# Moving the query's normalisation to earlier slots of a step, and the copies of the turned rows to ScalarE

## The diff under test

The query's moments move from slot 9 to slot 3 of a step, its root on GpSimd from slot 11 to slot 4, its row pass from slot 13 to slot 6. The copies of the turned rows out of `ps_m` (`x_t` in slot 2, `f_t` in slots 6 and 20) go from VectorE to ScalarE, and TensorE waits for them on ScalarE's semaphore.

```diff
 SMALL = {
-    FIRST: {0: "v", 2: "v", 4: "v", ...
-    MID: {0: "v", 1: "v", 2: "v", 3: "v", 4: "v", 5: "a", 6: "v", ...
-    LAST: {0: "v", 1: "v", 3: "v", 5: "a", 6: "v", ... 20: "v", ...
+    FIRST: {0: "v", 2: "a", 4: "v", ...
+    MID: {0: "v", 1: "v", 2: "a", 3: "v", 4: "v", 5: "a", 6: "a", ...
+    LAST: {0: "v", 1: "v", 3: "v", 5: "a", 6: "a", ... 20: "a", ...
 # GpSimd
-                if j == 11 and s + 1 < STEPS - 1:
+                if j == 4 and s + 1 < STEPS - 1:
                     root(0, s + 2)
 # TensorE, before the queries of slot 4; likewise for 6 and 20
-                pe.wait_ge(small_out_v, small_count(kind, s, 2, "v"))
+                pe.wait_ge(small_out_a, small_count(kind, s, 2, "a"))
 # ScalarE, take()
+            elif j in (2, 6, 20):
+                act.activation((x_t if j == 2 else f_t)[:, :], ps_m[:, 0:128], ACT.Copy).then_inc(small_out_a, 1)
 # VectorE, take()
-            if j in (2, 6, 20):
-                dve.wait_ge(small, small_count(kind, s, j))
-                dve.tensor_copy((x_t if j == 2 else f_t)[:, :], ps_m[:, 0:128]).then_inc(small_out_v, 1)
 # VectorE, body()
-                if j == 9 and s + 1 < STEPS - 1:
+                if j == 3 and s + 1 < STEPS - 1:
                     moments_of(0, x_all[:, (s + 2) % B, :])
-                if j == 13 and s + 1 < STEPS - 1:
+                if j == 6 and s + 1 < STEPS - 1:
                     dve.wait_ge(sd_ready[0], s + 2)
                     normalise(0, x_all[:, (s + 2) % B, :], x_n, xn_ready)
```

More of the change, by code:

```diff
@@ L43 @@
 SMALL = {
-    FIRST: {0: "v", 2: "v", 4: "v", 5: "a", 7: "a", 8: "v", 9: "a", 11: "a", 12: "v", 13: "a", 15: "a"},
-    MID: {0: "v", 1: "v", 2: "v", 3: "v", 4: "v", 5: "a", 6: "v", 7: "a", 8: "v", 9: "a", 10: "a",
+    FIRST: {0: "v", 2: "a", 4: "v", 5: "a", 7: "a", 8: "v", 9: "a", 11: "a", 12: "v", 13: "a", 15: "a"},
+    MID: {0: "v", 1: "v", 2: "a", 3: "v", 4: "v", 5: "a", 6: "a", 7: "a", 8: "v", 9: "a", 10: "a",
           11: "a", 12: "v", 13: "a", 14: "v", 15: "a"},
-    LAST: {0: "v", 1: "v", 3: "v", 5: "a", 6: "v", 7: "a", 9: "a", 10: "a", 11: "a", 13: "a", 14: "v",
-           15: "a", 17: "v", 19: "v", 20: "v", 21: "a", 22: "v"},
+    LAST: {0: "v", 1: "v", 3: "v", 5: "a", 6: "a", 7: "a", 9: "a", 10: "a", 11: "a", 13: "a", 14: "v",
+           15: "a", 17: "v", 19: "v", 20: "a", 21: "a", 22: "v"},
 }
@@ L460, in small_product @@
                 pe.wait_ge(ffn_in, 48 * ((s - 1 + (j == 21)) // B + 1))
-                pe.wait_ge(small_out_v, small_count(kind, s, 6 if j == 10 else 20, "v"))
+                pe.wait_ge(small_out_a, small_count(kind, s, 6 if j == 10 else 20, "a"))
                 for c in range(FC):
@@ L641, in take @@
         def take(kind, s, j):
-            if j in (2, 6, 20):
-                dve.wait_ge(small, small_count(kind, s, j))
-                dve.tensor_copy((x_t if j == 2 else f_t)[:, :], ps_m[:, 0:128]).then_inc(small_out_v, 1)
-            elif j in (14, 22):
+            if j in (14, 22):
                 dve.wait_ge(small, small_count(kind, s, j))
```

## The computation

```python
def _norm(x):
    m = jnp.mean(x, axis=-1, keepdims=True)
    s = jnp.sqrt(jnp.mean((x - m) ** 2, axis=-1, keepdims=True))
    return (x - m) / (s + EPS)

# _attention(x, src, dist, bias, ...)
q = jnp.einsum('bfd,dnh->bfnh', x, Wq) * H ** (-0.5)
hbias = jax.nn.relu(dist[..., None] @ Wth + bth)      # 32 hidden units per entry
qs_bias = (hbias @ Wto + bto)[..., 0]                 # 128 x 2048 per sample
logits = jnp.einsum('btnh,bfnh->bnft', k, q) + bias + qs_bias[:, None]
w = jax.nn.softmax(logits, axis=-1)
out = jnp.einsum('bnft,btnh->bfnh', w, v)
# a layer
x = x + _attention(_norm(x), ...)
x = x + jax.nn.relu(_norm(x) @ Wf1 + bf1) @ Wf2 + bf2
```

## Where the time went without the edit

| | before |
|---|---|
| time, median of 3 runs (us) | 2204.45 (2194.79 to 2207.74) |
| the profiled execution: time, span (us) | 2199.02, 2197.2 |
| busy over the span: PE, DVE, ACT, POOL (us) | 1962.5, 1938.9, 1777.6, 1778.8 |
| busy from 700 to 1100 us: PE, DVE, ACT, POOL (us) | 370.68, 386.55, 355.29, 368.53 |
| share of the DMA engines in that stretch | 0.91 |
| 300 to 1900 us: ACT L503 waits for DVE L600 (us) | 147.5 |
| 300 to 1900 us: DVE L637 waits for PE L381 (us) | 23.0 |
| 300 to 1900 us: PE L404 waits for DMA of probs_t (us) | 25.0 |

### One profiled run, no edit

The page is one execution under the profiler, slowest core; times in us unless marked ns, Lnnn a source line. Parts: engine busy times, 40 slices in busy tenths (PEclk is TensorE's granted clock), DMA queues, the critical chain, the costliest instruction groups (busy, mean ns, idle before and its releaser), DMA issues. The chain is left out here.

```text
span 2197.2 us, 34414 instructions
## 1 busy us (share of the span) xinstructions
PE 1962.5 (89%) x12305; PEld 1295.9 (59%) x12305; DVE 1938.9 (88%) x2911; ACT 1777.6 (81%) x1721; POOL 1778.8 (81%) x1025
## 2 busy tenths in 40 slices
PE   3769899999999999999999999989998999987779
PEld 3745555565656565655655565656565656655567
DVE  6989999999999999999999999999999999842541
ACT  5879888998989898988998898989898889742343
POOL 3438989999999889998999899989899898996200
PEclk8679999999999999999999999999999999998789
DMA  6739898999999989989898989999898989886300
GB/s 209 275 108 172 153 185 165 182 167 196 173 183 182 173 174 162 188 168 185 161 195 159 189 164 182 168 179 185 171 193 161 187 140 175 154 163 116 87 1 6
DMA packets 1100894, 359.03 MB, mean 163 GB/s; under 512 B 1075310, under 2 KB 1087284, under 8 KB 1092404
## 3 DMA queue, kind: packets, MB, share of 16 engines
q1 hardware_dynamic: 1096316, 356.61, 81.9%
q10 hardware_dynamic: 4408, 0.22, 0.1%
HBM read 75.47 MB, written 12.85 MB: 40 GB/s over the span
## 5 line engine op out<-in xcount | busy, mean ns | idle before, releaser
L503 ACT ACTIVATE unit<-side,gw_all 128x2048 f32<-128x2048 f32 x480 | 1003.1, 2090 | 169.1 <-DVE ps_g L600 165.9
L293 POOL TENSOR_TENSOR part<-probs,part 128x1024 f16<-128x1024 f32 x512 | 1111.3, 2192 | 20.7 <-DMA probs_t<-part 1.7
L600 DVE SCALAR_TENSOR_TENSOR ps_g<-unit,gw_all,ps_g 128x1536 f32<-128x1536 f32 x450 | 937.0, 2082 | 0.0
L404 PE MATMUL ps_u<-probs_t,ctx_h 128*128 128x256 f16 x6144 | 759.6, 274 | 47.8 <-DMA probs_t<-part 47.6
L381 PE MATMUL ps_s<-ctx_t,q_t 128*128 128x512 f16 x2976 | 730.2, 382 | 62.7 <-DVE tops L638 60.4
L404 PEld LDWEIGHTS ps_u<-probs_t,ctx_h 128*128 128x128 f16 x6144 | 598.8, 98 | 239.2 <-issue 78.7
L638 DVE CUSTOM_DVE_ANT_0 probs<-ps_s,bias 128x1024 f32<-128x1024 f32 x496 | 605.2, 1220 | 32.8 <-issue 24.7
L284 POOL CAST part<-probs 128x2048 f16<-128x2048 f32 x256 | 484.4, 1892 | 123.0 <-ACT probs L556 119.2
L381 PEld LDWEIGHTS ps_s<-ctx_t,q_t 128*128 128x128 f16 x2976 | 271.6, 98 | 475.2 <-DVE tops L638 179.0
L556 ACT ACTIVATE probs<-probs,negmax 128x2048 f32<-128x2048 f32 x256 | 510.3, 1993 | 39.1 <-DVE negmax L674 38.9
L417 PE MATMUL ps_g<-unit,diag 128*128 128x512 f32 x450 | 232.4, 598 | 10.7 <-DVE ps_g L600 10.7
(11 more groups left out here) (199 smaller groups left out, 1405.8 us busy)
## 6 DMA issues: line engine op xcount, KB each, us to landing
side<-in_fside_BxSxS SPq DMA_DIRECT2D x16, 1024.0 KB, 7.4
mask<-in_mask_Bx1x1xS_ff SPq DMA_DIRECT2D x16, 1024.0 KB, 6.7
ctx_h<-ctx_parts SPq DMA_DIRECT2D x15, 1024.0 KB, 6.4
probs_t<-part SPq DMA_TRANSPOSE x512, 4.5
ctx_parts<-ctx_h SPq DMA_DIRECT2D x4, 1024.0 KB, 6.6
score_weights<-w_score SPq DMA_DIRECT2D x4, 1024.0 KB, 4.4
value_weights<-w_value SPq DMA_DIRECT2D x4, 1024.0 KB, 4.8
w<-in_L_ffn_w SPq DMA_DIRECT2D x16, 256.0 KB
```

Of the source, the lines that this page charges most:

```text
L293: pool.tensor_tensor(part[:, j % 2, 1, lo:hi], probs[:, j % 2, lo:hi], part[:, j % 2, 0, lo:hi], ALU.subtract).then_inc(done, 1)
L404: mm = pe.matmul(out, ctx_h[:, of % 2, c_part, k, :], probs_t[:, pair % 2, p_part, k, :, :].rearrange("p h f -> p (h f)"), start=k == 0 an ...
L503: act.activation(unit[:, m % 2, :], side[:, lo:lo + T], ACT.Relu, scale=gw(to, k), bias=gw(to, K + k)).then_inc(unit_ready, 1)
L600: dve.scalar_tensor_tensor(out=bias[:, 1 - par, :] if m == K - 1 else ps_g[:, 0:hi], in0=unit[:, m % 2, 0:hi], scalar=gw(s + 1, 2 * K + m) ...
```

## On the chip

New time over old: 0.9866, so faster.

| | before | after |
|---|---|---|
| time, median (us) | 2201.91 (2194.79 to 2207.74, 4 runs) | 2171.41 (2168.34 to 2174.42, 4 runs) |
| the profiled execution: time, span (us) | 2199.02, 2197.2 | 2174.42, 2172.6 |
| busy over the span: PE, DVE, ACT, POOL (us) | 1962.5, 1938.9, 1777.6, 1778.8 | 1956.2, 1911.6, 1779.9, 1777.8 |

The ratio is 0.9866, 95% interval 0.9844 to 0.9889: faster by 30.5 us, 1.3%, where 19 us had been forecast. The 2201.91 us of the kernel before are a median of four runs; with three of them it was 2204.45.

A forecast was written before the change was run, and what follows sets the result against it. VectorE was taken to bound the steps. The row pass's 17 us and the copies' about 9 made about 26 us shed, three quarters arriving as 19 us (0.9%): 2185 us, between 2173 and 2200.

The forecast's parts named there:

- The pass in slot 13 is long because of GpSimd's subtraction, and will be short in slot 6: Query's row pass on VectorE: 346 ns in GpSimd's gap in slot 6, not 1661 on average; 17 us go over 13 passes.
- VectorE sheds about 26 us: VectorE over the kernel: 17 us from the shorter row pass and about 9 from the copies leave it.
- Three quarters of what VectorE sheds will arrive: Of VectorE's 26 us, 19 us (0.9%) come off the time, since TensorE and the DMA engines are close behind.
- Moments and root only move, and are worth nothing: Query's moments and root change slots without a gain counted; the root falls where GpSimd waits anyway.
- The copies are worth about 9 us, before the discount: Copies leave VectorE for ScalarE: 4.0 and 3.7 us in the stretch, about 9 over the kernel, before taking three quarters.
- The way to a slower kernel: Slot 6 pass stays at 2 us, ScalarE's copies delay 31 slots by 0.3 us: about 2213 us; slower by over 0.5%: 0.06.

## Review

### Why the prediction was right in its direction and wrong in its size

The main cause of the 30.5 us is that VectorE's row pass for the query no longer waits for an instruction that GpSimd is in the middle of. With the old kernel's slots and copies all left in place, and only this pass put into a form that GpSimd doesn't hold, the pass fell from 2.05 to 0.41 us and the kernel from 2202.4 to 2180.0 us: 22.4 of the 30.5.

- **The pass in slot 13 is long because of GpSimd's subtraction, and will be short in slot 6.** Right. All 14 passes in slot 6 took 0.35 us, 18.8 us less in all. That the hold and not the place mattered, the run with the other form in the old slot shows. The Trainium skill, SBUF — State Buffer, section Who interferes with whom, says that this kind of operation (`tensor_scalar`) can run in a mode that needs the pair of ports which VectorE shares with GpSimd, that whichever engine issues first has the pair for its whole instruction, and that the other blocks. With that the trace agrees: 11 of 14 passes ended when the subtraction did.
- **VectorE sheds about 26 us.** It shed 27.3, but that this came so close is in part luck. The copies took 3.8 us off its busy time when moved alone, not 9, and the first bias sum of each step, which the forecast left out, became shorter by 4.9 us over the 15 steps.
- **Three quarters of what VectorE sheds will arrive.** This is the step that failed most. The short pass in the old slot took 17.1 us from VectorE's busy time and 22.4 from the kernel (18 to 28 by the interval). So the pass came through in full, not at 0.75; whether it gives somewhat more than its length isn't resolved. With the pass put back into slot 13 the busy time rose by 23.1 us, 4.3 us of bias sums that became longer again included, and the time by 22.7, in which the clock, below, had a share. TensorE's 93% (370.68 of 400 us) and the DMA's 91% in the steady steps were read as a limit close behind, but a high share says nothing of which wait ends last.
- **Not in the forecast: TensorE's clock.** A load of 19.1 us put on VectorE in slot 6 (statistics that nobody uses) cost 25.6 us. Behind it TensorE stood idle for 2.0 us or more in each of 14 steps. In eight of them its granted clock then fell to 0.50 (1.2 GHz), its next twelve products took up to 2.77 us and not 1.47, and VectorE waited 0.8 to 1.4 us for scores; in the six steps in which the clock stayed at 1.00 VectorE waited 0.04 us at most. In the kernel before, the long pass also held up the query's remainder, for which TensorE's matmuls waited 18.9 us between 300 and 1880 us, against 6.0 after. But VectorE's idle time in slots 13 and 14 together hardly differs, 8.3 us before and 7.5 after, so a gain of the kernel by this wait was not shown.
- **Moments and root only move, and are worth nothing.** Wrong. Moved alone, with the pass left in slot 13, they brought 8.8 us (2202.9 to 2194.1, copies on ScalarE both times) and 5.9 us (2180.0 to 2174.1, short pass both times, within the noise by itself). The new place was read, the old one was not: behind the mask in slot 10, GpSimd runs through the root to the end of the next subtraction with no gap above 0.1 us, in all 14 steps. There a root of 0.55 us makes VectorE, which overwrites what this subtraction reads, idle some 0.4 us more a step in slot 12 (9.9 us over 15 steps against 4.8). Moments and root were always moved together, so what the moments add isn't shown.
- **The copies are worth about 9 us, before the discount.** Wrong. Alone they left the time at 2202.9 us, 1.0011 of the kernel before. With the moves in place their share isn't resolved (0.9866 with, 0.9879 without, intervals overlapping). In the trace the gain reappears as idle time in slot 3, where VectorE waits for TensorE and TensorE for the turned probabilities: 24.0 us against 18.3 without the copies, and 16.8 against 10.4 with the moves in place. That these waits grow because of the copies was not shown; they differ by several us from step to step, a kernel with the copies left on VectorE (the short pass in the old slot) has 19.8, and what ties them to the copies stays open.
- **The way to a slower kernel.** It did not come: no pass was caught by GpSimd in slot 6, and ScalarE's copies (0.25 us each) did not slow the kernel beyond its noise.

In sum, by the medians: pass 22 to 23 us, moments and root 6 to 9, copies 0. The forecast had 17 for the pass, nothing for the root, 9 for the copies, and a quarter off the sum. The error in the discount and the root outweighed that in the copies. Of the 13.6 us between the 2185 us that were forecast and the 2171.4 measured, 2.5 are no error of the working: the forecast was counted from 2204.45 us, and the median before is 2201.91.

### What to carry to other kernels

Compare the same instruction at its different places: where its mean time differs several times over with the same shape, look at what the other engine was running at its start and end, and move it into a gap or give it another form. Work taken off the bounding engine in one piece came back in full here, while two small copies a step returned nothing; ask of each piece which wait behind it ends last. Look at the granted clock as well: where a delay leaves TensorE idle, the time can grow by more than the delay, as its next products may run at half the clock, here in eight steps of 14. When an instruction is moved, read the old place as closely as the new one: here GpSimd had a backlog, and the 0.55 us of the root counted there.

### What the runs showed of the hardware

The accumulating form of the same operation took 0.40 to 0.41 us in all 14 places of slot 13 while GpSimd's subtraction ran, where the plain form took 2.05 in 11. Here it depends on the form, not on the shape or the memory, whether VectorE is held. The row statistics were never held either: 0.28 to 0.30 us, also with a subtraction running.

The hold goes both ways. The first bias sum of a step reads two operands from SBUF, the unit and the mask, and in three steps it met GpSimd in another order after the change. Timeline of VectorE and of GpSimd there, in the kernel after:

```profile
494.70 2.42 DVE L602 SCALAR_TENSOR_TENSOR ps_g<-unit,gw_all,mask 128x2048 f32<-128x2048 f32 x1
```

```profile
490.72 4.25 POOL L293 TENSOR_TENSOR part<-probs,part 128x1024 f16<-128x1024 f32 x2
494.91 2.46 POOL L317 TENSOR_TENSOR diag<-ident,gw_all 128x128 f32<-128x128 f32 x1
```

Here VectorE came in at the boundary between GpSimd's subtraction and its diagonal: the sum took 2.42 us (3.97 before), and GpSimd's diagonal, 0.40 us elsewhere, took 2.46 and ended just behind it. Summed over the 15 steps these sums fell from 49.2 to 44.3 us, a part of the fall in VectorE's busy time that the forecast had not seen.
